# First stage reordered, last samples in smaller pieces, and TensorE products at a stage change

## What was changed

- The image is loaded in seven pieces on two queues, ahead of the constants. The bias table is no longer loaded in `prepare` but in four parts, one for each pair of heads, issued by ScalarE during `sample`.
- The diagonal matrices are made on ScalarE instead of GpSimd (27 products, between the start and the square root). The remainders of the query parts are taken on VectorE instead of GpSimd, in two batches around the copies of the convolutions. Two more activations load a function's table ahead of its use.
- The means go to the patches in 14 strided transfers instead of 32, after all patches have landed. The store of the query parts is issued at the start of `sample`.
- Samples are stored as four pieces of four sets and three pieces of two sets. ScalarE issues the direct transfers, SyncE the stores; the last store waits for the direct ones. The inputs of the window stage are loaded after the second store.
- TensorE does 5 products of 512 columns after the last set, and 8 after the first key projections; nothing reads them.
- Keys are projected two windows ahead instead of three, and ScalarE issues the stacking of the first window's keys.

```diff
-FULL = NS // STORE
-LEFT_OVER = NS - FULL * STORE
+FULL = 4
+ENDS, END_STORE = 3, 2 * SET
+SLACK = FULL * STORE + ENDS * END_STORE - NS
 OFFSETS = (SETS - 1) * SET + C
-STORES = FULL + 1
...
-                sp.dma_start(t[:, 0:FIRST * ROWT], d["x_win"][:, 0:FIRST * ROWT]).then_inc(x_in[0], DMA)
-                for dst, src in ((gmat, d["group_mean"]), (ident, d["identity"])):
-                    sp.dma_start(dst[:], src).then_inc(consts_in, DMA)
+                for i in range(0, WH, 2):
+                    sp.dma_start(t[:, cols_of(i)], d["x_win"][:, cols_of(i)]).then_inc(x_in[i], DMA)
+                    if i == 0:
+                        sp.dma_start(ident[:], d["identity"]).then_inc(ident_in, DMA)
+                sp.dma_start(gmat[:], d["group_mean"]).then_inc(gmat_in, DMA)
                 front.load(sp, d)
                 front.load_means(sp)
-                sp.wait_ge(third_part, BY_DVE)
-                sp.wait_ge(third_by_dve, WH - BY_DVE)
-                sp.dma_start(d["qw_parts"].rearrange("p c t -> c p t"), parts).then_inc(front.q_stored, DMA)
 
...
 
-                pool.wait_ge(params_in, PARAMS * DMA)
-                pool.wait_ge(consts_in, 2 * DMA)
-                for n in range(3):
-                    shape = [C, TAPS, C]
-                    pool.tensor_tensor(diagonals[:, n], ident[:].unsqueeze(1).to_broadcast(shape),
-                                       taps[:, n].unsqueeze(2).to_broadcast(shape), ALU.mult).then_inc(diag_ok, 1)
-                for i in range(WH):
-                    cols = slice(i * ROWT, (i + 1) * ROWT)
-                    pool.wait_ge(first_part, i + 1)
-                    pool.tensor_tensor(q_win[:, cols], q_win[:, cols], parts[:, 0, cols], ALU.subtract).then_inc(rest_ok, 1)
-                    if 0 < i <= BY_DVE:
-                        third(pool, i - 1, third_part)
...
+                def rest(i):
+                    dve.wait_ge(first_part, i + 1)
+                    dve.tensor_tensor(q_win[:, cols_of(i)], q_win[:, cols_of(i)], parts[:, 0, cols_of(i)], ALU.subtract).then_inc(rest_ok, 1)
+
+                def third(i):
+                    dve.wait_ge(second_part, i + 1)
+                    dve.tensor_tensor(parts[:, 2, cols_of(i)], q_win[:, cols_of(i)], parts[:, 1, cols_of(i)],
+                                      ALU.subtract).then_inc(front.third_part, 1)
...
                 dve.wait_ge(conv_mm, 1)
                 dve.tensor_copy(c1[:, 1 + PE_ROWS:, 1:], conv_ps(RS - PE_ROWS, RS)).then_inc(conv_out, 1)
+                for i in range(EARLY):
+                    rest(i)
                 dve.wait_ge(conv_mm, 2)
                 dve.tensor_copy(c2[:, 1:, 1:], conv_ps(RS // 2, RS // 2)).then_inc(conv_out, 1)
-                for i in range(BY_DVE, WH):
-                    third(dve, i, third_by_dve)
+                for i in range(EARLY, WH):
+                    rest(i)
+                for i in range(WH):
+                    third(i)
...
+                for i in range(1, WH, 2):
+                    act.dma_start(t[:, cols_of(i)], d["x_win"][:, cols_of(i)]).then_inc(x_in[i], DMA)
+                    if i == 1:
+                        act.dma_start(taps[:], d["conv_taps"]).then_inc(taps_in, DMA)
+                act.dma_start(wq[:], d["wq_t"]).then_inc(wq_in, DMA)
+                for dst, src in ((small[:, 0:1], d["bq"]), (small[:, 1:2], d["gamma"]), (small[:, 2:3], d["beta"])):
                     act.dma_start(dst, src).then_inc(params_in, DMA)
-                act.dma_start(kept.bias[:], d["bias_table"]).then_inc(kept.bias_in, DMA)
+
+                act.wait_ge(ones_set, 1)
+                act.activation(func_sets[:, 0:1], ones[:, 0:1], ACT.Sqrt)
+                act.wait_ge(ident_in, DMA)
+                act.wait_ge(taps_in, DMA)
+                for n in range(3):
+                    for tap in range(TAPS):
+                        last = act.activation(diagonals[:, n, tap], ident[:], ACT.Copy, scale=taps[:, n, tap:tap + 1])
+                    last.then_inc(diag_ok, 1)
                 act.wait_ge(dve_done, TO_VAR)
                 act.activation(std[:], var[:], ACT.Sqrt).then_inc(gn_sqrt, 1)
+
+                act.activation(func_sets[:, 1:2], ones[:, 0:1], ACT.Gelu)
                 act.wait_ge(zeroed, 3)
                 act.wait_ge(params_in, PARAMS * DMA)
...
-                    act.activation(parts[:, 0, cols], q_win[:, cols], ACT.Copy).then_inc(first_part, 1)
-                    if i:
-                        act.wait_ge(rest_ok, i)
-                        before = slice((i - 1) * ROWT, i * ROWT)
-                        act.activation(parts[:, 1, before], q_win[:, before], ACT.Copy).then_inc(second_part, 1)
-                act.wait_ge(rest_ok, WH)
-                last = slice((WH - 1) * ROWT, WH * ROWT)
-                act.activation(parts[:, 1, last], q_win[:, last], ACT.Copy).then_inc(second_part, 1)
+                    act.activation(parts[:, 0, cols_of(i)], q_win[:, cols_of(i)], ACT.Copy).then_inc(first_part, 1)
+
+                def second(i):
+                    act.wait_ge(rest_ok, i + 1)
+                    act.activation(parts[:, 1, cols_of(i)], q_win[:, cols_of(i)], ACT.Copy).then_inc(second_part, 1)
+
+                for i in range(EARLY):
+                    second(i)
                 act.wait_ge(conv_mm, 3)
                 act.wait_ge(features_zeroed, 1)
                 for g in range(GROUPS):
                     rows = slice(GC * g, GC * g + GC)
...
+            yield slice(32 * r, 32 * r + 3 * SC), slice(0, SHOTS)
+        shot, row = self.place(RS - 1)
+        yield slice(row, row + 2 * SC + 1, SC), slice(shot, shot + 1)
+        period = SET // math.gcd(SET, RS)
+        apart = period * RS // SET * SHOTS
+        for first in range(period):
+            shot, row = self.place(RS * first)
+            last = max(self.place(s)[0] for s in range(RS * first, NS, RS * period))
+            if first == 0:
+
+                yield slice(row + 3 * SC, row + 6 * SC + 1, 3 * SC), slice(shot, shot + 1)
+                shot += apart
+            yield slice(row, row + 6 * SC + 1, 3 * SC), slice(shot, last + 1, apart)
+
...
         sp.wait_ge(self.mean_ok, 1)
-        waited = set()
+        for i in range(self.PIECES):
+            sp.wait_ge(self.patch_in[i], DMA)
+        shots_of = self.patch[:].rearrange("p q k c -> p (q k) c")
+        for rows, shots in self.beyond():
+            n, count = len(range(C)[rows]), len(range(SETS * SHOTS)[shots])
+            sp.dma_start(shots_of[rows, shots], self.mean_rows[0:n].unsqueeze(1).to_broadcast([n, count, C])).then_inc(self.means_in, DMA)
...
+        BIAS_AT = (0, 2, PER + 1)
...
+        halves = [out_sb[0].rearrange("p w s -> p (w s)")[:, 0:NW * END_STORE], out_sb[0].rearrange("p w s -> p (w s)")[:, NW * END_STORE:],
+                  out_sb[1].rearrange("p w s -> p (w s)")[:, 0:NW * END_STORE]]
+        end_sb = [half.rearrange("p (w s) -> p w s", w=NW) for half in halves]
...
-                kept.load_for_windows(sp, d)
-                for u in range(STORES):
-                    sets = min(PER * (u + 1), SETS)
+                sp.wait_ge(front.third_part, WH)
+                sp.dma_start(d["qw_parts"].rearrange("p c t -> c p t"), front.q_parts[:]).then_inc(front.q_stored, DMA)
+                def wait_copied(sets):
+
                     sp.wait_ge(act_out, 2 * sets)
                     sp.wait_ge(dve_out, 2 * sets)
-                    count = STORE if u < FULL else LEFT_OVER
-                    sp.dma_start(kept.samp[:, 0:kept.DIRECT, STORE * u:STORE * u + count], out_sb[u % 2][:, 0:kept.DIRECT, 0:count]).then_inc(
-                        direct[u % 2], DMA)
-                    sp.dma_start(d["samples"][u] if u < FULL else d["samples_end"], out_sb[u % 2][:, :, 0:count]).then_inc(stored[u % 2], DMA)
+
+                for u in range(FULL):
+                    wait_copied(PER * (u + 1))
+                    sp.dma_start(d["samples"][u], out_sb[u % 2][:]).then_inc(stored[u % 2], DMA)
+                    if u == 1:
+                        kept.load_for_windows(sp, d)
+                for e in range(ENDS):
+                    wait_copied(PER * FULL + 2 * (e + 1))
+                    if e == ENDS - 1:
+                        sp.wait_ge(direct[0], DMA * len(STORED[0]))
+                        sp.wait_ge(direct[1], DMA * len(STORED[1]))
+                    sp.dma_start(d["samples_end"][e], end_sb[e]).then_inc(stored[e // 2], DMA)
 
...
+                def keep_warm(count):
+
+                    for i in range(count):
+                        pe.matmul(ops[i % 2][:, 0:512], front.patch[:, 0, 0], front.patch[:, 0:2].rearrange("p q k c -> p (q k c)")[:, 0:512],
+                                  start=True, stop=True)
...
+                    if q == SETS - 1:
+                        keep_warm(5)
...
+                def bias_of(g):
+                    act.dma_start(kept.bias[:, g], d["bias_table"][:, g]).then_inc(kept.bias_in, DMA)
+
```

(74 more changed lines are left out.)

83 lines of the change are left out of this document (42 added, 41 removed).

## What the kernel has to compute

```python
v = (x - group_mean(x)) / sqrt(group_var(x) + eps)      # 32 groups, B=4, C=128, 56x56
q = conv1x1(v, Wq, bq)
o = dwconv3x3(dwconv3x3(dwconv3x3(q, dw1, 2), dw2, 2), dw3, 2)
o = gelu(bn(o)); off = tanh(conv1x1(o, off_w)) * ranges * 2
samp = bilinear_gather(v, grid + off)                   # 49 windows x 784 samples
k, v_ = conv1x1(samp, Wk, bk), conv1x1(samp, Wv, bv)    # 8 heads of 16
attn = softmax(q_window @ k * C**-0.5 + bias(posembed)) # 49 windows, 64 x 784 per head
x = x + conv1x1(attn @ v_, Wp, bp)
# then full attention over the tokens, and top 2 of 8 experts of 256 hidden units
```

## The kernel as it stood

| what | value |
|---|---|
| time, median of 3 runs | 1429.83 us (1379.53 to 1470.16) |
| the profiled execution's own time | 1377.52 us |
| its span on the slowest core | 1375.7 us |
| span, all 8 cores | 1370.7 to 1375.7 us, granted clock 0.950 to 0.956 |
| busy, share of the span | PE 92%, DVE 71%, ACT 59%, POOL 16% |
| first stage | 0 to 58.7 us |
| sampling stage | 58.7 to about 147 us |
| window stage | about 147 to 668 us |

### Profiler output for the unedited kernel

How to read it: one execution, slowest core, us unless ns; L and a number is a source line. 1 busy time by engine, 2 the same in 40 slices (tenths; PEclk the granted TensorE clock), 3 DMA queues, 4 the chain that set the end, 5 groups by cost and what they waited for, 6 DMA issues and landing times. The chain is left out here.

```text
span 1375.7 us, 27785 instructions; the slowest of 8 cores (1370.7 to 1375.7 us)
## 1 busy us (share of the span) xinstructions
PE 1264.2 (92%) x10686; PEld 701.8 (51%) x10686; DVE 983.4 (71%) x1925; ACT 817.8 (59%) x1409; POOL 217.2 (16%) x267
## 2 busy tenths in 40 slices
PE   4499399999999999999887899999999999989999
PEld 2477267777777777777552133333333333323444
DVE  6388367777777777777546888989879798824673
ACT  3277176666666666666442066666666766677542
POOL 5222233232223232222035000000000000000000
PEclk9799699999999999999877599999999999999999
DMA  9547985756666665755035000000000000001000
GB/s 288 168 185 264 257 216 155 189 148 176 167 166 160 173 164 157 185 151 134 2 95 162 31 1 7 1 7 1 7 4 5 19 1 18 1 7 30 6 7 12
DMA packets 114694, 134.97 MB, mean 98 GB/s; under 512 B 24488, under 2 KB 112087, under 8 KB 113151
## 3 DMA queue, kind: packets, MB, share of 16 engines
q1 hardware_dynamic: 113554, 126.89, 33.9%
q10 hardware_dynamic: 1008, 6.31, 1.4%
HBM read 41.15 MB, written 24.49 MB: 48 GB/s over the span
## 5 line engine op out<-in xcount | busy, mean ns | idle before, releaser
L1656 DVE TENSOR_REDUCE maxima_of_parts<-max_ps 128x1 f32<-128x448 f32 x686 | 383.7, 617 | 52.1 <-PE max_ps L1514 45.1
L1712 ACT ACTIVATE weights<-s_ps 128x768 f32<-128x768 f32 (+1 forms) x400 | 308.7, 823 | 146.6 <-PE s_ps L1529 146.0
L995 DVE CUSTOM_DVE_ANT_1 minus_logits<-logits_ps,bias_table 128x784 f32<-128x784 f32 x196 | 189.9, 970 | 78.3 <-PE logits_ps L873 78.3
L1514 PE MATMUL max_ps<-k_stack,q_stack 96*128 96x448 bf16 (+1 forms) x728 | 237.0, 378 | 3.1 <-DVE maxima_of_parts L1656 3.0
L1100 ACT ACTIVATE probs<-minus_logits,minus_max 128x784 f32<-128x784 f32 x196 | 185.3, 945 | 86.1 <-DVE minus_max L995 86.1
L1529 PE MATMUL s_ps<-q_stack,k_stack 99*128 99x384 bf16 (+1 forms) x800 | 197.2, 333 | 6.8 <-ACT weights L1712 5.9
L1542 PE MATMUL sums_ps<-weights,values 128*32 128x384 f32 (+1 forms) x1600 | 175.3, 510 | 0.7 <-ACT weights L1712 0.3
L763 DVE COPY probs_turned<-turned_ps 128x512 f32<-128x512 f32 x196 | 135.2, 690 | 48.8 <-PE turned_ps L897 48.8
L897 PE MATMUL turned_ps<-identity_w,probs 128*128 128x128 f32 x1176 | 163.6, 275 | 1.3 <-ACT probs L1100 0.9
L1514 PEld LDWEIGHTS max_ps<-k_stack,q_stack 96*128 96x128 bf16 (+1 forms) x728 | 66.6, 97 | 170.0 <-DVE maxima_of_parts L1656 133.1
L897 PEld LDWEIGHTS turned_ps<-identity_w,probs 128*128 128x128 f32 x1176 | 133.7, 141 | 32.3 <-issue 23.7
(11 more groups left out here) (220 smaller groups left out, 1417.8 us busy)
## 6 DMA issues: line engine op xcount, KB each, us to landing
k_window_stack<-k_window_parts SPq DMA_DIRECT2D x294, 196.0 KB, 3.8
samp<-scratch_samples SPq DMA_DIRECT2D x46, 360.0 KB, 3.0
scratch_samples<-samples_sb SPq DMA_DIRECT2D x3, 3528.0 KB, 12.7
scratch_samples<-parts_then_samples SPq DMA_DIRECT2D x2, 3528.0 KB, 13.7
bias_table<-in_bias_table ACTq DMA_DIRECT2D x1, 5408.0 KB, 28.9
q_window_stack<-scratch_qw_parts SPq DMA_DIRECT2D x42, 112.0 KB, 3.6
k_stack<-w SPq DMA_DIRECT2D x42, 112.0 KB, 2.3
patch<-in_patches SPq DMA_DIRECT2D x3, 1152.0 KB
```

The source lines that it names most:

```text
L995: dve.tensor_tensor_reduce(out=logit[:, g].rearrange("p (h r c) -> p h r c", h=2, c=RS), in0=wide_bank("logits", n, g)[:, :, 0:HS].rearran ...
L1514: last = pe.matmul(bank[size * place_of:size * place_of + size, 0:ROWT], qs[u][0:KD, j, first:first + size], ks[u][0:KD, j, keys], start=T ...
L1656: dve.tensor_reduce(most[:, half, i, kc:kc + 1], bank[:, 0:ROWT], AX.X, ALU.max).then_inc(max_out, 1)
L1712: act.activation(prob[:, k % RING, :, 0:width], sps[s % 2][:, :, 0:width], ACT.Exp, scale=float(HC ** -0.5)).then_inc(weights_ok, 1)
```

## Timing with the edit

The edit saved 1.2% of the run time.

The changed kernel takes 1362.1 us (median of 20 executions) against 1379.37 us for the kernel before, taken in the same rounds. The ratio is 0.9881, 95% interval 0.9861 to 0.9900: faster by 1.2%, or 16 us. In the profiled execution of the changed kernel one core was disturbed (core 6, 1383.1 us at a granted clock of 0.941, the others 1355.5 to 1357.8 us), so the changed kernel's lines are read on core 2, the core of the rows before.

What follows compares the result with a forecast made beforehand. The first stage's end was taken as set by VectorE's half of the first convolution and SyncE's issues. Terms -20 - 6 - 3 - 1 + 1 = -29 us, from the profiled 1377.5 us, gave 1349 us, range 1334 to 1374.

Steps and rivals of the forecast that it cites:

- The first stage: Up to the sampling stage's start: GpSimd out, fewer small transfers and earlier patches bring that start to 39 us from 58.7, -20 us.
- The sampling stage and the stage change: Sampling to first logits: -6 us on the gap after the last direct transfer, -1 us for a wait, +1 us for shared queues.
- a wait for a store before set 20: In the sampling stage: the 1.06 us that ScalarE waits for a store before set 20 would go, -1 us.
- the bias parts: In the sampling stage: the bias table's quarters share the queues with the sample stores, +1 us.
- The warm TensorE and the first steps: At the window stage's start: smaller last stores, first keys issued from ScalarE and a warm TensorE shorten the first steps, -3 us.
- The way to the other side, a lead of two windows: In the window steps: keys projected two windows ahead might land late; 1 us waited in each of 47 steps would give 1395 us.

## Looking back

### Why the prediction was right in its direction and range, and too large by twelve microseconds

The forecast was 1349 us out of a sum of -29 us, with a range of 1334 to 1374 and 0.53 on a gain of more than 2%. Measured were 1362.1 us and a ratio of 0.9881 (0.9861 to 0.9900), a gain within 2%, which had been given 0.42. The time lies in the range; the gain is a little over half of the sum.

**The main cause.** The gain is the earlier start of the sampling stage, 41.4 us instead of 58.6, and the part that it hangs on most is that the 5.4 MB bias table no longer travels beside the image patches. With the table loaded in the first stage again, and all else changed, the patches landed 33.9 us after their issue instead of 17.7, the sampling stage started at 56.8 us, and the kernel took 1376.65 us, 0.998 of the time before. The other two parts are needed too, since the stage ends with the later of two chains. With the work of GpSimd put back the convolutions were the last and the sampling stage started at 49.8 us (ratio 0.992); with 32 small transfers instead of 14, at 47.4 us (ratio 0.9912). The three losses, 15.4, 8.4 and 6.0 us, add up to 29.8, more than the 17.2 gained together: each part pays only where the other chain is already short. The table moved alone, in the kernel before, started the sampling stage at 52.6 us, where the slow convolutions ended. The image in seven pieces and the moved store of the query parts were not taken back alone.

**The first stage, forecast at -20 us: right in mechanism, mis-sized.** It measured -17.2. That GpSimd slows VectorE's multiply-adds was read rightly from two rows, 0.90 us beside it and 0.33 without; they measured 0.37, and 0.90 again with GpSimd's work back. The Trainium skill, page "SBUF — State Buffer", section "Who interferes with whom", states that a VectorE instruction with two inputs in SBUF contends with a GpSimd instruction that reads SBUF. By that rule GpSimd's subtractions beside the convolution slow it; the trace agrees, 5.89 us against 14.46 for the same sixteen. The features (the result of the convolutions, with which the next stage starts) were forecast 13 us sooner, 9 for the convolution and 4 for the normalized input. On core 2, from which the rows came, it was 11.7; by the medians of the eight cores it was 16.0 (54.1 to 38.0), as most cores were later than core 2 before. That did not set the end of the stage. What ended it were the small transfers of the group means into the patches: they started at 30.2 us, when the patches had landed, and took 0.78 us each where 0.71 was reckoned, 10.95 in all, so that the stage ended at 41.9 on core 2 and not at 39.

The table on ScalarE's queue delayed the patches on SyncE's by 16 us (33.9 against 17.7), though no wait joins the two. The Trainium skill, page "DMA: Bandwidth & Descriptors", section "Issuing engines are not separate DMA queues", states that transfers of all issuing engines end up on the same 16 DMA engines and interleave, and the trace agrees with it by these 16 us.

**The sampling stage and the stage change, forecast at -6 - 1 + 1: the step that failed.** The forecast had 6 us from the last copied samples to the first logits, 1 us from a wait for a store before set 20 of the 22 sets of samples that would go, and 1 us lost to the parts of the bias table. From the first sampling product to the first logits nothing was gained, 109.0 us before and 109.3 after, where the sum had 6 us. The stage change itself did gain 3.5 of the 6 us. The sampling stage lost 3.8 us where its balance was put at zero, and not through the bias parts, which were the term charged for it: with the table loaded in the first stage it still took 90.0 us.

Two costs of the direct transfers on ScalarE were left out (the copies of the first three windows' samples straight into the window stage's buffer). At five of them ScalarE waits for VectorE and issues while TensorE needs its tanh, 0.52 to 0.75 us each. And a direct transfer of 216 KB beside its store of 3528 KB landed after 12.8 to 17.7 us on core 2, where the kernel before had 2.5 to 3.1, so that the wait before set 20 did not go but grew there from 1.06 to 2.73 us. That term of 1 us was also read from one core: in the kernel before six of the eight cores have no such wait, in the changed one five of the seven undisturbed ones have 2.5 to 3.0 us.

With ScalarE's tanh moved ahead of the direct transfer's waits and issue, about half of what the pauses cost came back: the stage took 88.4 us instead of 89.8 and the first logits came 107.7 us behind the first product instead of 109.3, while the wait before set 20 grew to 3.4 to 4.4 us. The kernel's ratio, 0.9886, cannot be told from 0.9881. With the direct transfers on SyncE the stage took 86.9 us where the clock held, but the first logits came no sooner (109.6 us), since the last store waits for the last direct transfer, 3.1 to 5.6 us instead of 2.2 to 3.3, and the way from the first key projection to the first logits was 2 us longer; what stretched that way was not tried.

**The warm TensorE and the first steps, forecast at -3: two thirds of it came, and not from the clock.** The first step gained 2.1 us. Without the thirteen extra products the kernel took 1361.76 us against 1362.1, and the first step 10.4 us against 10.7. They hold the clock at 1.00 for the projections, 2.87 us instead of 5.57, but the five of them that stand ahead of the stage's end put the first projection off, to 3.1 us behind the last store instead of 1.0, and behind the projections TensorE waits 3.1 us for the keys' transfers (core 2), and the clock is 0.50 again in the first step. What did shorten that step was only argued from the traces: ScalarE's 1.28 us table load no longer stands ahead of the first exponential, and two windows' keys are split ahead of it instead of three.

**The way to the other side, a lead of two windows: it did not come.** From the first turned probabilities to the attention stage it is 506.9 us before and 507.0 after on core 2, and 0.7 us more after than before by the medians of the eight cores. Over those steps the profile shows no wait for the stacked keys on any core, where 47 waits of 1 us had been feared.

**What the sum did not have.** The untouched stages took 1.6 us longer by the medians, 0.8 by the cores' own lengths. They have one long stretch at a granted clock of 0.50, some 52 to 108 us after their first product, and its end came 1.6 us later behind that product than before (medians 109.2 and 107.6 us); what moves it was not tried.

### What to carry to other kernels

Ask of each early transfer who shares the DMA engines with it and which chain waits behind it: a large table that is needed 100 us later cost 15 us by travelling beside the patches. Where several chains end a stage together, take them all down or expect little, and price a part by taking it back out of the finished whole. A small transfer that someone waits for landed soonest here ahead of a large one on the same queue, as long as no earlier large one was still on it; before a warm-up of TensorE is added, look whether the engine idles again between it and the work, and what the extra products themselves put off. Read a wait on several cores before it becomes a term of a sum.

### What the runs showed of the hardware that was not expected

The granted clock of a core can fall in the middle of dense work. In the profiled executions it went from 1.00 to 0.50 inside the sampling stage, well ahead of the wait before set 20 and what follows it, on thirteen cores: seven with the bias table moved alone, three with the direct transfers on SyncE, and one each in the changed kernel, with the work of GpSimd back and with the tanh moved ahead. It stayed there for 3 to 137 us, with PE busy nearly all the time, on most of them until close to the stage's end. With the table moved alone this befell cores of all six executions, and with the direct transfers on SyncE cores of all four, other cores each time. Core 6 of the changed kernel's profiled execution, timeline and windows:

```profile
78.54 0.47 PE L591 MATMUL samples_ps<-spread,patch 32*64 32x147 f32 x4 [1.43 <-issue]
```

```profile
90.00:120.00 30.00, 30.00 (x262) 23.89 (x254) 14.44 (x28) 11.39 (x21) 4.79 (x5) 0.50 0.33 132
```

On all thirteen TensorE had stood still for 0.75 us or more in the few microseconds before the fall. On nine it was a stop of 1.06 to 2.60 us with nothing in the profile to release it; on the other four it was a wait of 0.75 to 1.32 us for VectorE or ScalarE. Such a stop is not enough by itself: with the direct transfers on SyncE cores 0 and 6 had stops of 1.17 and 1.14 us and kept the clock at 1.00, and the changed kernel has a wait of 0.73 us for ScalarE on every undisturbed core, without a fall.

None of the 33 executions of the kernel before that ran beside the experiments, and none of the ten of the kernel with the table back in the first stage, shows it on a single core. Every kernel that loads parts of the table in the sampling stage does so in some execution; of the changed kernel's twenty it was three (1377.24, 1385.2 and 1385.25 us), which is a cost of the change that its median does not show.

The load of the DMA engines does not explain it alone. In the stretches just before the falls that were looked at it was 0.7 to 1.1 on most cores, but on cores that kept their clock it was as high in the same stretch (0.92 to 1.07 on core 4 with the direct transfers on SyncE), and with the work of GpSimd back core 4 fell at 121.3 us when it had been 0.24 for the 5 us before:

```profile
116.00:121.00 5.00, 4.38 (x82) 3.37 (x74) 4.29 (x10) 2.92 (x8) 1.00 (x2) 1.00 0.24 95
```

What causes TensorE's stops, and whether they cause the fall, was not isolated: no run changed the one alone.
